# Routed experts: 32 padded expert pairs one by one, against 24 full tiles with all gathers first

## The chip, the cores and the metric

One core of one Trainium2 chip runs the whole program. The metric is the time of one execution on the device in microseconds (us); the lower it is, the better.

## The reference

Four residual steps on x of 4 batches x 1024 tokens x 128 channels, each on a layer-normed x: softmax attention with 16 heads, a mixture of experts, an attention without softmax, and the same mixture of experts again. The change lies in the mixture of experts:

```python
E, K, H, F = (64, 6, 128, 64)
CAP = 2 * ((256 * K + E - 1) // E)              # 48
scores = sigmoid(x @ router_weight.T)           # 4096 tokens x 64 experts
_, top_idx = top_k(scores + expert_bias, K)
top_scores = take_along_axis(scores, top_idx, axis=1)
probs = top_scores / (sum(top_scores) + 1e-20)
...                                             # token_of, sorted_e: (token, expert) pairs in order of expert
valid = pos < CAP                               # only an expert's first 48 tokens count
xs = zeros(E * CAP + 1, h).at[slot].set(x[token_of])[:-1].reshape(E, CAP, h)
hmid = gelu(einsum('ech,ehf->ecf', xs, w1))
y = einsum('ecf,efh->ech', hmid, w2)
out = zeros(t, h).at[token_of].add(y[slot] * pair_w)
shared = gelu(x @ sw1.T) @ sw2.T
return out + shared
```

So each layer of experts works on 64 x 48 = 3072 slots, whatever the routing. The same w1 and w2 serve both layers.

## The kernel before, in words

`build` runs `attention_a`, then `experts` (layer 0), `attention_b` and `experts` (layer 1). Each part is one or more blocks; at the end of a block all engines meet. POOL issues the indirect DMAs (gathers and scatters by a list of row numbers); SP issues all other DMAs, on one queue.

`experts` has three blocks.

- `router` (L752): per batch g, POOL normalises x into `xn` (L951), SP stores it into the HBM `table` (L836), PE and ACT make scores, DVE marks the six best experts (L974 to L999) and POOL makes the weights (L962), which SP stores beside the rows (L838). POOL's normalisation of batch g + 2 waits for the store of batch g and stands ahead of the weights of batch g in POOL's program. Then DVE picks each expert's first 48 tokens by rounds of `max` and `match_replace` (L1017, L1018, L1022, L1023), PE turns the list (L905), and DVE makes `gather_idx` and `scatter_idx` (L1029 to L1035). Beside this PE and ACT do the shared expert.
- `routed` (L1038): 32 pairs (expert m and expert m + 32), each in its own tile of 128 rows, of which 2 x 48 are filled and 2 x 16 are padding. Per pair POOL copies a column of the index tables (L1092, L1104), gathers 128 rows of `table` (L1095), PE transposes them (L1123), multiplies by w1 (L1136), ACT applies gelu, PE multiplies by w2 (L1143), DVE scales by the router's weight (L1175), and POOL adds the rows to `zbuf` in HBM by a scatter (L1111). A token can be in both experts of a pair, so the two halves of a tile go to two planes of `zbuf`, ZR rows apart. One semaphore, `scattered`, counts the scatters, and each scatter waits until the one before it has landed. SP loads w1 and w2 of four pairs per round (L1086, L1087). All engines run loops of 8 rounds by 4 pairs.
- `combine` (L1180): SP loads both planes (L1199), DVE and POOL add them and the shared expert's output to x.

POOL's routed loop in its core, L1102 to L1114:

```python
for u in range(R):
    m = R * j + u
    nc.gpsimd.tensor_copy(si[u][:, :], scatter_idx[:, ds(m, 1)]).then_inc(idx_ready, 1)
    pool.wait_ge(y_scaled, 2 * m + 1)
    gather((m + AHEAD) % HE, (u + AHEAD) % R, 2 * m + AHEAD + 2)
    if u:
        pool.wait_ge(scattered, 16 * m)
    pool.wait_ge(y_scaled, 2 * m + 3)
    nc.gpsimd.indirect_dma_start(out=zb, ..., in_=ys[u % 2][:, :], compute_op=ALU.add).then_inc(scattered, 16)
pool.wait_ge(scattered, 16 * R * (j + 1))
```

## Time and profile before

| What | Value |
|---|---|
| Runs of the kernel before | 1918.04, 1917.84 and 1913.06 us, median 1917.84 us |
| Span of the profiled execution | 1916.2 us (its time outside the span is not told; the median is 1.6 us above it) |
| PE / DVE / ACT / POOL busy | 78% / 57% / 46% / 41% of the span |
| `attention_a` | from 0 to about 1257 us |
| Layer 0: router, routed, combine | 1257.0 to 1349.4, to 1518.3, to 1549.0 us |
| `attention_b` | to 1628.0 us |
| Layer 1: router, routed, combine | to 1718.3, to 1888.3, to 1916.2 us |
| DMA, mean over the span | 39 GB/s |

The boundaries are where the last operation of one block and the first of the next stand in the timeline. Busy shares are averages over stages with different limits, so a stage is read by itself: what its busiest engine does, what that engine waits for, and how long one turn of its loop takes. The granted TensorE clock is a share of full speed, 2.4 GHz; 0.50 is 1.2 GHz. For an indirect DMA the row's duration is POOL's own work on it; its landing is told separately.

### The profile page before, as it was taken

Reading aid. Unit: us, or ns where it says so; the run is one execution under the profiler, and the core shown is the slowest. Engines: PE = TensorE matmul, PEld = TensorE weight load, DVE = VectorE, ACT = ScalarE, POOL = GpSimd, SP = SyncE. Lnnn points to the kernel's source line nnn. Section 1 sums busy time; section 2 is a strip of 40 time slices with the busy share of each in tenths; the row PEclk is TensorE's granted clock in tenths of the full one; section 3 lists DMA queues with packets and bytes.
Section 4 is the critical chain, followed back from the end, with each engine's and each line's share of the span. In section 5 each row is a group of like instructions: output and inputs, shape, how many; then the busy total and the mean of one; then the engine's idle time right before and its main releaser. Section 6 shows DMA issues by size and latency. Waiting matters only on the chain. (4 is left out here: it accounts for less than half of the span.)

```text
span 1916.2 us, 38148 instructions
## 1 busy us (share of the span) xinstructions
PE 1487.7 (78%) x11790; PEld 1114.1 (58%) x11790; DVE 1099.6 (57%) x2200; ACT 874.2 (46%) x1922; POOL 791.3 (41%) x596
## 2 busy tenths in 40 slices
PE   4899999999999999999999999957333157473330
PEld 2677777777777777777777777745111035441110
DVE  5557666766765766676676666669322265682213
ACT  3466666666666666666666666613000012220000
POOL 2534533443453443344345344421456420305654
PEclk7899999999999999999999999977555579585555
DMA  7100000000000000000000000021233500303335
GB/s 238 38 17 15 15 30 15 15 30 15 15 23 22 15 15 30 15 15 30 15 15 16 29 15 15 15 57 38 49 67 56 112 16 1 90 20 56 67 55 143
DMA packets 93693, 74.59 MB, mean 39 GB/s; under 512 B 16160, under 2 KB 86144, under 8 KB 93408
## 3 DMA queue, kind: packets, MB, share of 16 engines
q1 hardware_dynamic: 81088, 63.17, 11.0%
q0 software_dynamic: 12576, 11.08, 4.2%
q8 instruction: 13, 0.21, 0.0%
q14 instruction: 16, 0.13, 0.0%
HBM read 36.21 MB, written 21.23 MB: 30 GB/s over the span
## 5 line engine op out<-in xcount | busy, mean ns | idle before, releaser
L579 ACT ACTIVATE probs<-S,negmax 128x640 f32<-128x640 f32 (+7 forms) x512 | 379.5, 741 | 348.0 <-DVE negmax L666 332.6
L666 DVE TENSOR_REDUCE negmax<-S 128x1 f32<-128x640 f32 (+7 forms) x512 | 385.9, 754 | 262.0 <-PE S L425 256.7
L718 POOL TENSOR_TENSOR KL<-KT,KH 64x1024 fp32r<-64x1024 f32 x132 | 323.9, 2454 | 105.8 <-ACT KH L538 90.6
L442 PE MATMUL TP<-ident,probs 128*128 128x128 f32 x2320 | 355.9, 281 | 8.5 <-ACT PT L555 7.9
L442 PEld LDWEIGHTS TP<-ident,probs 128*128 128x128 f32 x2320 | 257.2, 141 | 157.9 <-issue 143.8
L455 PE MATMUL O<-PT,V 128*64 128x128 f32 x4668 | 313.1, 279 | 0.0
L422 PE MATMUL S<-KH,Q 128*128 128x512 f32 (+3 forms) x768 | 302.2, 393 | 11.0 <-POOL KL L718 11.0
L711 POOL TENSOR_TENSOR Q<-QT,Q 64x1024 fp32r<-64x1024 f32 x66 | 156.6, 2372 | 363.3 <-ACT Q L538 339.5
L643 DVE COPY PT<-TP 128x512 f32<-128x512 f32 (+3 forms) x386 | 203.2, 554 | 151.8 <-PE TP L442 148.4
L455 PEld LDWEIGHTS O<-PT,V 128*64 128x64 f32 x4668 | 250.9, 137 | 20.5 <-issue 5.5
L422 PE MATMUL S<-KL,Q 128*128 128x512 f32 (+3 forms) x768 | 256.2, 346 | 0.0
L555 ACT ACTIVATE PT<-TP 128x512 f32<-128x512 f32 (+3 forms) x386 | 173.4, 485 | 74.2 <-PE TP L442 74.2
L1175 DVE TENSOR_SCALAR ys_f<-yq_f,rows_f 64x128 f32<-64x128 f32 x128 | 44.7, 350 | 235.2 <-POOL gi_f L1092 149.2
L1123 PE MATMUL tg_f<-ident,rows_f 128*128 128x128 f32 x66 | 31.3, 475 | 182.9 <-DMA rows_f<-table,gi_f 182.9
L422 PEld LDWEIGHTS S<-KH,Q 128*128 128x128 f32 x768 | 147.7, 192 | 24.9 <-issue 12.6
L422 PEld LDWEIGHTS S<-KL,Q 128*128 128x128 f32 x768 | 146.8, 191 | 10.9
L387 PE MATMUL G<-xb,wqk 128*128 128x512 f32 x264 | 147.1, 640 | 3.7 <-PEq L158 1.5
L1155 ACT ACTIVATE hid_f<-hq_f 128x64 f32<-128x64 f32 x64 | 14.3, 223 | 292.2 <-PE hq_f L1136 292.2
L725 POOL COPY rinv_wide<-rinv 128x1024 f32<-128x1024 f32 x33 | 34.3, 1041 | 241.5 <-DVE rinv L655 241.5
L1123 PEld LDWEIGHTS tg_f<-ident,rows_f 128*128 128x128 f32 x66 | 12.0, 182 | 208.1 <-DMA rows_f<-table,gi_f 206.8
L1111 POOL DMA_INDIRECT zbuf<-ys_f,si_f x64 | 102.1, 1595 | 41.7 <-issue 24.9
L425 PE MATMUL S<-causal,ident_bf 128*128 128x128 bf16 x512 | 118.3, 231 | 0.0
(154 smaller groups left out, 2003.7 us busy)
## 6 DMA issues: line engine op xcount, KB each, us to landing
xb<-XT SPq DMA_DIRECT2D x32, 512.0 KB, 3.2
zbuf<-zero_tile SPq DMA_DIRECT2D x16, 528.0 KB, 5.6
w_f<-w_in SPq DMA_DIRECT2D x128, 64.0 KB, 2.2
z_f<-zbuf SPq DMA_DIRECT2D x16, 512.0 KB, 7.2
wqk<-wqk_in SPq DMA_DIRECT2D x32, 128.0 KB, 2.0
table<-xn_f SPq DMA_DIRECT2D x8, 512.0 KB, 4.0
wu<-wu_in SPq DMA_DIRECT2D x33, 64.0 KB, 2.7
X<-x_in SPq DMA_DIRECT2D x4, 512.0 KB, 5.7
```

Of the source, the lines that this page charges most:

```text
L387: last = nc.tensor.matmul(G[:, :], wqk[:, par, "qk".index(kind), :], xb[:, par, cols], start=True, stop=True)
L422: nc.tensor.matmul(S[h][:, a * P:b * P], Q2[:, u, h, i * P:(i + 1) * P], part[:, u, h, a * P:b * P], start=part is KH, stop=part is KL and ...
L425: nc.tensor.matmul(S[h][:, i * P:(i + 1) * P], ident_bf[:, :], causal[:, :], start=False, stop=True).then_inc(scores_ready, 1)
L442: last = nc.tensor.transpose(TP[n % 2][:, (k - a) * P:(k - a + 1) * P], probs[:, h, pi % 2, k * P:(k + 1) * P], ident[:, :])
L455: last = nc.tensor.matmul(O[OWN[h], (pi % GT) * P:(pi % GT + 1) * P], V[:, pu, k, h * HD:(h + 1) * HD], PT[:, h, pi % 2, k * P:(k + 1) * P ...
L555: nc.scalar.activation(PT[:, 1, pi % 2, a * P:b * P], TP[(m + r) % 2][:, 0:(b - a) * P], ACT.Copy).then_inc(pt_act, 1)
L579: nc.scalar.activation(probs[:, h, i % 2, 0:w], S[h][:, 0:w], ACT.Exp, bias=negmax[:, i % 2, h:h + 1], accum_out=rowsum[:, u, i, h:h + 1]) ...
L643: nc.vector.tensor_copy(PT[:, 0, pi % 2, a * P:b * P], TP[r % 2][:, 0:(b - a) * P])\
L666: nc.vector.tensor_reduce(out=negmax[:, i % 2, h:h + 1], in_=S[h][:, 0:(i + 1) * P], op=ALU.max, axis=AX.X, negate=True).then_inc(max_read ...
L711: nc.gpsimd.tensor_tensor(Q2[OTHER[h], par, h, :], QT[OWN[h], :], Q2[OWN[h], par, h, :].bitcast(F32), ALU.subtract).then_inc(q_split, 1)
L718: nc.gpsimd.tensor_tensor(KL[rows, par, h, :], KT[OWN[h], :], KH[OWN[h], par, h, :].bitcast(F32), ALU.subtract).then_inc(k_split, 1)
L1111: nc.gpsimd.indirect_dma_start(out=zb, out_offset=bass.IndirectOffsetOnAxis(ap=si[u][:, 0:1], axis=0), in_=ys[u % 2][:, :], in_offset=None ...
```

## The change

The 3072 slots are laid into 24 tiles of 128 in order of expert, so that three tiles hold eight experts (four of the lower 32, four of the upper 32) and no row is padding. `routed` has no loops: POOL issues all 24 gathers first, into 24 buffers and straight from columns of `gather_idx`, then the 24 scatters. Tile t goes to plane t % 2 with a semaphore of its own, and a scatter waits for the scatter two before it. A token that occurs more than once in a tile is summed by a product with a 0/1 matrix (`same`), and all but its first occurrence go to spare rows; DVE makes this matrix and the destinations at the start of `routed`. PE, ACT and DVE work in eight groups of three tiles. w1 and w2 are loaded whole (32 x 128 x 128 floats each) by SP in layer 0's router and kept in SBUF. Four small constant tables (`picks`) are made by POOL at the start of the program. Because more semaphores are held, SP clears spent ones: 44 in layer 0's router, 58 in `attention_b`.

```diff
@@ router, SP
             sp.dma_start(sw2[:, :, :], sw2_in.rearrange("(k p) c -> p k c", p=P)).then_inc(rest_loaded, 16)
+            for used in old:
+                sp.sem_clear(used)
+            if weights_of:
+                w1, w2, w1_in, w2_in = weights_of
+                sp.dma_start(w1[:, :, :], w1_in.rearrange("m c f -> c m f")).then_inc(w_loaded, 16)
+                sp.dma_start(w2[:, :, :], w2_in.rearrange("m f c -> f m c")).then_inc(w_loaded, 16)
             for g in range(B):
                 sp.wait_ge(normed, (g + 1) * BT)
                 sp.dma_start(tab[:, g * BT:(g + 1) * BT, 0:C], xn[:, g % 2, :, :]).then_inc(xn_stored[g % 2], 16)
@@ router, PE and DVE at the end
-            nc.tensor.transpose(st[:, 0:HE], spread[:, :], ident[0:HE, 0:HE]).then_inc(mask_turned, 1)
+            nc.tensor.transpose(st[0:CAP, 0:E], merged[:, :], ident[0:E, 0:E]).then_inc(mask_turned, 1)
+            pe.wait_ge(keys_ready, B + 2)
+            for r in range(GT3):
+                last = nc.tensor.matmul(st[:, (r + 1) * E:(r + 2) * E], picks.row_of[:, r, :], merged_t[:, :],
+                                        start=True, stop=True)
...
-                link(nc.vector.match_replace(keys[:, :], first[:, r * 8:(r + 1) * 8], keys[:, :], -1.0))
+                if r + 1 < CAP // 8:
+                    link(nc.vector.match_replace(keys[:, :], first[:, r * 8:(r + 1) * 8], keys[:, :], -1.0))
...
-            link(nc.vector.memset(spread[:, :], 0.0))
-            link(nc.vector.tensor_copy(spread[:, 0:CAP], merged[0:HE, :]))
-            nc.vector.tensor_copy(spread[:, HD:HD + CAP], merged[HE:, :]).then_inc(keys_ready, 1)
...
+            nc.vector.tensor_copy(merged_t[:, :], st[0:CAP, 0:E]).then_inc(keys_ready, 1)
+            for r in range(GT3):
+                ins = nc.vector.tensor_tensor(picked[:, r, :, :, :], st[...], picks.expert_of[...], ALU.mult)
+            link(nc.vector.tensor_reduce(out=slot_key[...], in_=picked[...], op=ALU.add, axis=AX.X))
...
-            link(nc.vector.tensor_scalar(spare[:, :], slot_key[:, :], 0.0, offs[:, HE:], ALU.is_equal, ALU.mult))
-            link(nc.vector.tensor_tensor(spare2[:, :], spare[:, :], offs[:, 0:HE], ALU.add))
-            link(nc.vector.tensor_tensor(scatter_idx[:, :], spare2[:, :], slot_tok[:, :], ALU.add))
@@ routed, POOL (the loop over pairs is gone)
+            for t in range(TILES):
+                nc.gpsimd.indirect_dma_start(out=rows[:, t, :], out_offset=None, in_=table,
+                                             in_offset=bass.IndirectOffsetOnAxis(ap=gather_idx[:, t:t + 1], axis=0))\
+                    .then_inc(gathered[t // GT3], 16)
+            pool.wait_ge(idx_ready, 1)
+            for t in range(TILES):
+                pool.wait_ge(sums_ready, t // GT3 + 1)
+                if t >= 2:
+                    pool.wait_ge(scattered[t % 2], 16 * (t // 2))
+                nc.gpsimd.indirect_dma_start(out=zb, out_offset=bass.IndirectOffsetOnAxis(ap=scatter_idx[:, t:t + 1], axis=0),
+                                             in_=sums[:, t, :], in_offset=None, compute_op=ALU.add)\
+                    .then_inc(scattered[t % 2], 16)
@@ routed, PE (turn: 3 transposes; first_product: 8 products; second_product: 7; add_repeats: 3 by same)
+            for g in range(EG + 2):
+                if g < EG:
+                    turn(g)
+                if 0 <= g - 1 < EG:
+                    first_product(g - 1)
+                if g >= 2:
+                    second_product(g - 2)
+                    add_repeats(g - 2)
@@ routed, DVE
+            for q in range(Q):
+                nc.vector.tensor_tensor(same[:, ts, :], mq[q % 2][...], slot_tok[...], ALU.is_equal)
+            for k in range(GT3):
+                link(nc.vector.tensor_tensor(before[:, :, :], same[:, ts, :], picks.earlier[...], ALU.mult))
+                link(nc.vector.tensor_reduce(out=repeats[:, ts], in_=before[:, :, :], op=ALU.add, axis=AX.X))
...
+            nc.vector.tensor_tensor(scatter_idx[:, :], moved[:, :], away[:, :], ALU.add).then_inc(idx_ready, 1)
+            for g in range(EG):
+                dve.wait_ge(gathered[g], 16 * GT3)
...
+                nc.vector.tensor_tensor(ys[:, g % 2, :, :], yq[g % 2][...], weight[...], ALU.mult).then_inc(y_scaled, 1)
@@ routed, SP (the 64 loads per layer are gone)
-                    sp.dma_start(w1[:, u, :], w1_in[ds(m, 1)].rearrange("a p c -> (a p) c")).then_inc(w_loaded[u], 16)
-                    sp.dma_start(w2[:, u, :], w2_in[ds(m, 1)].rearrange("a p c -> (a p) c")).then_inc(w_loaded[u], 16)
```

How the instructions stand now, at the two places where they moved most. On POOL, in `routed`, one pair of the loop before (`si_f` and `gi_f` are the copied index columns, `rows_f` the gathered rows, `zbuf` the scatter's target; the register rows belong to the loop's addresses):

```order
L1104 COPY si_f<-scatter_idx_f 128x1
L1105 ISA
L1092 ISA [waits y_scaled_f0]
L1092 COPY gi_f<-gather_idx_f 128x1
L1093 REGISTER_ALU
L1095 DMA rows_f<-table,gi_f 128x192 [waits idx_ready_f0]
L1108 REGISTER_ALU
L1109 REGISTER_ALU [waits scattered_f0]
L1111 DMA zbuf<-ys_f,si_f 8448x128 [waits y_scaled_f0]
```

Now, from the block's start:

```order
L1147 UNCONDITIONAL_BRANCH [waits barrier_Pool_Activation_PE_DVE_SP_gather]
L1150 DMA rows_f<-table,gather_idx_f 128x192 x24
L1158 DMA zbuf<-sums_f,scatter_idx_f 8448x128 [waits sums_ready_f0,idx_ready_f0]
L1158 DMA zbuf<-sums_f,scatter_idx_f 8448x128 [waits sums_ready_f0]
L1158 DMA zbuf<-sums_f,scatter_idx_f 8448x128 [waits scattered0_f0,sums_ready_f0]
L1158 DMA zbuf<-sums_f,scatter_idx_f 8448x128 [waits scattered1_f0,sums_ready_f0]
L1158 DMA zbuf<-sums_f,scatter_idx_f 8448x128 [waits scattered0_f0,sums_ready_f0]
```

A gather and a scatter stood in turns, each behind a copy; now the gathers stand together with no wait between them, and a scatter waits for the scatter two before it. Eighteen more scatters follow in the same way.

On SP, in layer 0's router, before (`sw_f` is the shared expert's weights, `table` the HBM table that is gathered from):

```order
L832 DMA sw_f<-sw_in 128x256
L833 DMA sw_f<-sw_in 128x2x128
L836 DMA table<-xn_f 128x8x128 [waits normed_f0]
L838 DMA table<-weights_f 128x8x64 [waits weights_ready_f0]
L836 DMA table<-xn_f 128x8x128 [waits normed_f0]
```

Now (`w` is w1, then w2; the ISA rows are the semaphore clears):

```order
L868 DMA sw_f<-sw_in 128x256
L869 DMA sw_f<-sw_in 128x2x128
L871 ISA x44
L874 DMA w<-w_in 128x32x128
L875 DMA w<-w_in 128x32x128
L878 DMA table<-xn_f 128x8x128 [waits normed_f0]
L880 DMA table<-weights_f 128x8x64 [waits weights_ready_f0]
L878 DMA table<-xn_f 128x8x128 [waits normed_f0]
```

The clears and the two whole weight loads stand ahead of the first table store; in layer 1's router nothing was added there.

## Rows read from the trace of the kernel before

**Rows 1.** Stretches: length, PE, PEld, DVE, ACT, POOL busy, PEclk, DMA share, GB/s.

```profile
1349.40:1518.30 168.90, 50.99 (x289) 25.80 (x289) 32.03 (x98) 7.35 (x34) 97.37 (x134) 0.50 0.33 58
...
1549.00:1628.00 79.00, 59.16 (x336) 45.72 (x336) 40.52 (x133) 20.46 (x40) 9.55 (x6) 0.94 0.02 5
...
1718.30:1888.30 170.00, 50.99 (x289) 25.77 (x289) 32.01 (x97) 7.34 (x33) 97.19 (x134) 0.50 0.33 57
...
1326.00:1346.00 20.00, 18.50 (x109) 13.53 (x108) 19.38 (x27) 8.96 (x12) 0.00 (x0) 1.00 0.00 0
1300.00:1306.00 6.00, 4.67 (x24) 4.31 (x24) 2.50 (x6) 2.22 (x3) 1.04 (x1) 0.50 0.66 187
```

**Rows 2.** Timeline, POOL at the routed stage's start: start, duration, what [idle before <-releaser].

```profile
1351.03 1.17 POOL L1095 DMA_INDIRECT rows_f<-table,gi_f  x1 [0.90 <-POOL gi_f L1092]
...
1353.18 0.99 POOL L1095 DMA_INDIRECT rows_f<-table,gi_f  x1 [0.77 <-POOL gi_f L1092]
```

**Rows 3.** Groups by line, 1349 to 1519 us: count | busy, mean ns | idle before.

```profile
L1111 POOL DMA_INDIRECT zbuf<-ys_f,si_f x32 | 51.0, 1595 | 20.1 <-issue 11.9 <-DMA zbuf<-ys_f,si_f 5.9 <-DVE ys_f L1175 2.3
L1095 POOL DMA_INDIRECT rows_f<-table,gi_f x35 | 35.2, 1005 | 26.8 <-POOL gi_f L1092 21.3 <-DVE ys_f L1175 5.5
```

**Rows 4.** Timeline, POOL, one gather and the four scatters of a round.

```profile
1379.84 1.00 POOL L1095 DMA_INDIRECT rows_f<-table,gi_f  x1 [0.78 <-DVE ys_f L1175]
1381.15 1.59 POOL L1111 DMA_INDIRECT zbuf<-ys_f,si_f  x1 [0.30 <-issue]
...
1385.32 1.60 POOL L1111 DMA_INDIRECT zbuf<-ys_f,si_f  x1 [0.49 <-issue]
...
1389.38 1.59 POOL L1111 DMA_INDIRECT zbuf<-ys_f,si_f  x1 [0.39 <-issue]
...
1393.77 1.59 POOL L1111 DMA_INDIRECT zbuf<-ys_f,si_f  x1 [0.71 <-issue]
```

**Rows 5.** DMA issues, 1349 to 1519 us: count, median us to landing.

```profile
zbuf<-ys_f,si_f POOLq DMA_INDIRECT x32, 3.4
```

**Rows 6.** Timeline, last scatter and first reload of each layer, POOL and SP.

```profile
1508.64 1.59 POOL L1111 DMA_INDIRECT zbuf<-ys_f,si_f  x1 [0.38 <-issue]
...
1518.27 4.29 SPq L1199 DMA_DIRECT2D z_f<-zbuf  x4
...
1878.71 1.60 POOL L1111 DMA_INDIRECT zbuf<-ys_f,si_f  x1 [0.59 <-issue]
1888.29 2.29 SPq L1199 DMA_DIRECT2D z_f<-zbuf  x3
```

**Rows 7.** Groups by line, 1257 to 1910 us: two of DVE in the router.

```profile
L1018 DVE MATCH_REPLACE8 keys_f<-first_f,keys_f 128x2048 f32<-128x2048 f32 x12 | 27.3, 2275 | 0.0
...
L974 DVE TENSOR_TENSOR biased_f<-scores_f,eb_f 128x512 f32<-128x512 f32 x8 | 5.5, 683 | 21.9 <-ACT scores_f L923 21.9
```

**Rows 8.** Timeline, PE: 16 products in the scores, 16 in the shared expert.

```profile
1300.99 3.67 PE L862 MATMUL lg_f<-rw_f,XT 128*128 128x64 f32 x16 [1.11 <-ACT XT L914]
...
1328.54 1.95 PE L901 MATMUL so_f<-sw_f,hidden_f 128*128 128x128 f32 x16
```

**Rows 9.** Timeline, table stores on SP, normalisations and weights on POOL, first router.

```profile
1273.22 0.47 SPq L836 DMA_DIRECT2D table<-xn_f  x1
...
1288.60 0.57 SPq L836 DMA_DIRECT2D table<-xn_f  x1
...
1280.23 3.95 POOL L951 TENSOR_SCALAR xn_f<-X,rstd,shift 128x128 f32<-128x128 f32 x8 [3.65 <-DMA table<-xn_f]
1287.12 1.04 POOL L962 TENSOR_TENSOR weights_f<-chosen_f,total_f 128x512 f32<-128x512 f32 x1 [2.94 <-DVE total_f L999]
1292.77 5.08 POOL L951 TENSOR_SCALAR xn_f<-X,rstd,shift 128x128 f32<-128x128 f32 x8 [4.61 <-DMA table<-xn_f]
```

**Rows 10.** DMA view, 1518 to 1545 us in 40 slices: GB/s while zbuf is reloaded.

```profile
GB/s 0 5 148 154 312 347 320 296 291 291 290 291 289 291 288 291 291 291 291 291 287 291 290 249 31 0 0 0 0 0 0 0 0 0 0 0 0 0 0 0
```

**Rows 11.** Timeline, POOL's first work after its clearing of buffers, start of the program.

```profile
19.17 1.13 POOL L202 COPY xb<-XT 128x1024 f32<-128x1024 f32 x1 [12.12 <-ACT XT L192]
```

More of the change, by code:

```diff
@@ L3 @@
 from contextlib import ExitStack
+from dataclasses import dataclass
+from typing import Any
 F32 = mybir.dt.float32
@@ L734, in _, with experts @@
             widen(NP)
-def experts(nc, X, XT, mean_var, rstd, shift, ident, rw_in, eb_in, w1_in, w2_in, sw1_in, sw2_in,
-            keyrow_in, offs_in, table, zbuf, layer, out):
+def experts(nc, X, XT, mean_var, rstd, shift, ident, rw_in, eb_in, w1_in, w2_in, w1, w2, picks, sw1_in, sw2_in,
+            keyrow_in, offs_in, table, zbuf, layer, out, spent):
     tag = f"f{layer}"
-    layernorm(nc, X, mean_var, rstd, shift, tag)
+    old = spent[:]
+    spent.clear()
+    layernorm(nc, X, mean_var, rstd, shift, tag, spent)
     ctx = ExitStack()
@@ L1089, in _ @@
         @block.gpsimd
         def _(pool):
-            def gather(m, u, done):
-                nc.gpsimd.tensor_copy(gi[u][:, :], gather_idx[:, ds(m, 1)]).then_inc(idx_ready, 1)
-                pool.wait_ge(idx_ready, done)
-                pool.nop(nofuse=True)
-                nc.gpsimd.indirect_dma_start(out=rows[u][:, :], out_offset=None, in_=table,
-                                             in_offset=bass.IndirectOffsetOnAxis(ap=gi[u][:, 0:1], axis=0))\
-                    .then_inc(gathered[u], 16)
@@ new lines, in _, with turn @@
+            for q in range(Q):
+                if q >= 2:
+                    pe.wait_ge(same_found, q - 1)
+                for k in range(GT):
+                    t = q * GT + k
+                    last = nc.tensor.transpose(mq[q % 2][:, k * P:(k + 1) * P],
+                                               slot_tok[:, t:t + 1].to_broadcast([P, P]), ident[:, :])
+                last.then_inc(toks_spread, 1)
+            def turn(g):
+                if g >= 2:
+                    pe.wait_ge(xs_copied, g - 1)
+                pe.wait_ge(gathered[g], 16 * GT3)
+                for r in range(GT3):
+                    last = nc.tensor.transpose(tg[g % 2][:, r * P:(r + 1) * P], rows[:, g * GT3 + r, 0:C], ident[:, :])
+                last.then_inc(rows_turned, 1)
@@ new lines, in add_repeats @@
+            def add_repeats(g):
+                pe.wait_ge(y_scaled, g + 1)
+                pe.wait_ge(same_found, Q)
+                if g >= 2:
+                    pe.wait_ge(sums_ready, g - 1)
+                for r in range(GT3):
+                    last = nc.tensor.matmul(mq[g % 2][:, r * P:(r + 1) * P], same[:, g * GT3 + r, :], ys[:, g % 2, r, :],
+                                            start=True, stop=True)
+                last.then_inc(y_summed, 1)
+            for g in range(EG + 2):
[3 more added lines that the diff above has]
+                    first_product(g - 1)
+                if g >= 2:
+                    second_product(g - 2)
+                    add_repeats(g - 2)
@@ L1179, in combine @@
-def combine(nc, X, zb, shared_out, mean_var, rstd, shift, out, tag):
+            nc.vector.memset(hid[:, :, :, :, :], 0.0).then_inc(hid_cleared, 1)
+            for q in range(Q):
+                dve.wait_ge(toks_spread, q + 1)
+                ts = slice(q * GT, (q + 1) * GT)
+                nc.vector.tensor_tensor(same[:, ts, :], mq[q % 2][:, :].rearrange("p (t j) -> p t j", t=GT),
+                                        slot_tok[:, ts].unsqueeze(2).to_broadcast([P, GT, P]), ALU.is_equal)\
+                    .then_inc(same_found, 1)
@@ L1296, in _ @@
                 sp.dma_start(dst[:, :], src).then_inc(loaded, 16)
+            for used in spent:
+                sp.sem_clear(used)
         @block.gpsimd
```

335 lines of the change are left out of this document (197 added, 138 removed).

## The prediction

> **What bounds the kernel now.** I first cut the span into stretches. The two routed stages take 168.9 and 170.0 us [rows 1], 338.9 us of 1916.2, and in neither is an engine that computes the limit: PE is busy for 51 us of 169, DVE for 32, while POOL has 97. So I read POOL there. Its 35 gathers and 32 scatters cost 1.0 and 1.6 us of its own time [rows 3], 86 us in all; the rest of a turn is what stands between them. Inside a round a scatter starts 4.17, 4.06 and 4.39 us after the one before it (starts at 1381.15, 1385.32, 1389.38 and 1393.77) [rows 4], while the scatters' median time to landing is 3.4 us [rows 5] and each waits for its predecessor to land. The routed stage is thus bound by a chain: scatter, landing, next scatter. The last place to read is the stage's end: from the last scatter's start to the first reload of zbuf 9.6 us pass, in both layers (1508.64 to 1518.27, 1878.71 to 1888.29) [rows 6].
>
> **The change, part by part.** The sum is made against the profiled execution's span, 1916.2 us. The median of the runs stands 1.6 us above it; I add that at the end.
>
> *Routed stage.* The chain now has these links.
>
> - Entry. The first gather started 1.6 us after the stage's start, at 1351.03 [rows 1, 2], with a copy of 0.2 us ahead of it, which goes: 1.4 us.
> - 24 gathers in a row. One costs POOL 1.0 us. From a gather to the next indirect DMA with nothing but address work between, the trace shows 1.31 us (1379.84 to 1381.15) [rows 4]. I take this: 24 x 1.31 = 31.4 us to the first scatter. Below, 24 x 1.00 = 24.0 us; above, the pitch with a copy and a wait between, 2.15 us [rows 2], 51.6 us. The new gathers have neither copy nor wait, so the true value lies near 1.31 or under it.
> - 23 steps between 24 scatters. Each waits for the one two before, so two are in flight and a step is half of the old chain: 4.21 us (mean of the three) / 2 = 2.10 us, or 48.3 us. A step can't be below POOL's own 1.59 + 0.30 us [rows 4] = 1.89, 43.5 us; if each takes the slowest old step, 4.39 / 2, it is 50.5 us.
> - Exit, as before: 9.6 us.
>
> Together 1.4 + 31.4 + 48.3 + 9.6 = 90.7 us per layer, 181.4 for two; the gain is 338.9 - 181.4 = **157.5 us**.
>
> The Trainium skill, page "DMA: Bandwidth & Descriptors", section "Anatomy of one DMA — SWDGE (gpsimd) path", gives a DMA from POOL a fixed 2.0 us plus its bytes over 436 GB/s, about 2.2 us for a scatter of 64 KB (an estimate by that page). By it the step would sit at the floor of 1.89 us and the time would be 10 us lower; the median landing of 3.4 us speaks against it, and decides.
>
> What has to hide under this chain: DVE's work on the destinations, six operations on 128 x 512 and three pairs on 128 x 1024 (as 683 ns per 512 columns [rows 7], 4.1 + 8.2 us) and some seven small ones, about 14 us. It must be done when the last gather is issued, at 31 us; if gathers cost only 1.0 us it still is. PE has 3 + 16 + 14 + 6 = 39 passes per group of three tiles (a product in fp32 counts two). At 2.4 GHz a pass costs 0.122 us (16 in 1.95, at a granted clock of 1.00) [rows 1, 8], so 4.8 us, plus about 0.9 us of waiting for DVE's scaling: 5.7 us, less than the 6.3 us of three scatters. The first group's sums come some 25 us after the first gather (nine gathers, a landing, one group's passes at 1.2 GHz), also before they are needed. I count the compute at nothing; without that cover see the third rival.
>
> The 128 small weight loads go. They ran on SP beside the chain; I give them nothing. The waits at the end of the eight old rounds are inside the 338.9.
>
> *Router's tail, both layers.* One pass over the keys goes, 2.3 us [rows 7], and some eight small operations; as many small ones come, with two more hand-overs to PE. I take -1.6 us per layer, between -2.3 and +0.7: **-3.2 us**.
>
> *Layer 0's router: weights ahead of the table.* Two loads of 2.1 MB now stand on SP's queue ahead of the first table store. Reloading zbuf has the same 512-byte pieces and runs at some 290 GB/s [rows 10], so 4.19 MB takes 14.5 us. Before, the store was issued at 1273.22 and POOL's third normalisation, which waits for it, started at 1280.23 [rows 9]; now that is 1294.7. Behind it in POOL's program stand the weights of batch 0, for which DVE waits in batch 1, and SP before its second store of rows. So: 1294.7 + 3.95 + 1.04 = 1299.7, then SP's two stores and the landing as before from the end of the weights (1287.12 + 1.04 = 1288.16) to 1292.77, 4.6 us, gives 1304.3 for the fourth normalisation, 11.6 us later than 1292.77. Everything after it (scores, masks, selection, the shared expert, which PE takes last) shifts with it: **+11.6 us**. Bounds: 0, if the loads let the store pass, and 14.5 + 2.6, if the 44 clears (0.06 us each, an estimate) delay the loads too. Most of the clears hide behind the loads that are already in the queue.
>
> *Start of the program.* POOL makes four small tables after its clearings; it then idled for 12.12 us [rows 11]. A few microseconds fit: 0. The clears in `attention_b` stand behind all of SP's loads there: 0. Attention itself is untouched.
>
> **Sum.** 1916.2 - 157.5 - 3.2 + 11.6 = 1767.1 us; with 1.6 us around it **1769 us**, 0.92 of the median.
>
> **The rivals.**
>
> 1. *DVE shuts POOL out of the gathers.* For: POOL and DVE have not been at work on large SBUF operands at once in the old routed stage, so its 1.0 us per gather says little. Against: gathers beside DVE's small copies kept that 1.0 us. If no gather moves while DVE works on the destinations, 14 us per layer are added: 1769 + 28 = 1797 us. The Trainium skill, page "SBUF — State Buffer", section "SBUF: two separate sides", says that GpSimd can't write a DMA's descriptors while DVE holds the port pair that they share; no run so far shows it on these gathers. By that rule it is 1797 us.
> 2. *Scatters still land one by one* (the change doesn't do what it says). They share one software queue; if the second's landing only starts after the first's, a step stays 4.21 us. Added: 2 x 23 x 2.11 = 97 us, 1866 us. Against: gathers and scatters were in flight together and the DMA engines were busy a third of the time [rows 1].
> 3. *PE binds at 1.2 GHz.* The clock granted in the routed stages was 0.50 [rows 1]. A pass at that clock costs 0.23 us (16 in 3.67) [rows 8], a group 39 x 0.23 + 0.9 = 9.8 us. The last group's sums are wanted 31.4 + 21 x 2.10 = 75.5 us after the first gather and come at 25 + 7 x 9.8 - 5 = 88.6 (the last two turns lack 22 passes): 13 us per layer, 1795 us. It decides from 7.2 us a group. For: that clock. Against: PE was then idle for 70% of the time; with 75% busy in `attention_b` the clock was 0.94 [rows 1], and the groups follow on one another.
> 4. *All at the lower bounds*: gathers at 1.0, steps at 1.89, stores not delayed: 1769 - 2 x (7.4 + 4.8) - 11.6 = 1733 us.
> 5. *Slower: two adding scatters in flight hold each other up.* Each reads and writes rows of zbuf. The gain of 149 us in the span is used up when a step is 149 / 46 = 3.2 us longer than 2.10, so at 5.3 us, that is 10.7 us from a scatter to the second after it, against 4.21 now. At 6.5 us a step it would be 1769 + 46 x 4.4 = 1971 us. Nothing in the trace comes near such landings.
>
> **How the numbers follow.** The forecast (with its bounds, 1745 to 1810) has 0.58, the rivals in their order 0.10, 0.09, 0.12, 0.08 and 0.03. The range 1735 to 1810 us takes in the forecast, rivals 1 and 3, most of what lies between the forecast and rival 4, and the upper bound of the gathers (24 x 0.84 = 20 us per layer, 1809); it leaves out rivals 2 and 5 and a part of 4, some 0.16. A measurement of this kernel can tell about 0.3%, 6 us, from no change. All cases but the last are faster by more: faster 0.96, same 0.01, slower 0.03.
>
> **What would show it.** In the profile after: routed stages of some 91 us; gathers about 1.3 us apart; scatters about 2.1 us apart, each ended by the landing of the one two before; the third normalisation of the first router some 14 us later, and none in the second. Gathers that start late while DVE multiplies show rival 1, steps of 4 us rival 2, scatters that wait for ACT's sums rival 3. The prediction fails if two steps take longer than one old scatter chain, 4.2 us, or if the stage's end, which I carry over unexplained, is not 9.6 us.

## The result, and the profile after

The changed kernel takes 1760.03 us (median of 4 runs, 1757.68 to 1760.76) against 1917.92 us of the kernel before beside it: a ratio of 0.918, 95% interval 0.916 to 0.919. The profiled execution took 1760.68 us with a span of 1758.9 us. The forecast was 1769 us, with a range of 1735 to 1810: 9 us too long, with the time inside the range.

Cut into stretches the execution looks like this (columns as in [rows 1]; router, routed stage, reload with layer norm, and `attention_b` of the first layer, then router and routed stage of the second):

```profile
1268.50:1357.30 88.80, 58.54 (x299) 45.98 (x299) 59.24 (x171) 23.46 (x29) 19.00 (x36) 0.68 0.37 99
1357.30:1446.10 88.80, 39.26 (x336) 26.78 (x336) 20.07 (x45) 12.82 (x33) 61.46 (x48) 0.70 0.32 45
1446.10:1476.80 30.70, 0.00 (x0) 0.00 (x0) 21.27 (x75) 1.51 (x2) 12.54 (x5) 0.50 0.55 137
1476.80:1555.10 78.30, 58.87 (x336) 45.33 (x336) 40.50 (x133) 20.48 (x40) 9.52 (x6) 0.94 0.02 6
1565.40:1642.90 77.50, 59.01 (x299) 46.12 (x299) 59.35 (x171) 23.46 (x29) 20.21 (x36) 0.70 0.23 59
1642.90:1731.30 88.40, 56.84 (x336) 37.53 (x336) 20.42 (x45) 13.26 (x33) 61.02 (x48) 0.52 0.32 45
```

The two routed stages take 88.8 and 88.4 us where they took 168.9 and 170.0 [rows 1]. POOL is now busy for 61 us of 89, with 48 indirect DMAs instead of 67; no other engine is as busy there, though PE comes near it in the second layer (56.84 us), of which more below. The routers differ, 88.8 us in the first layer against 77.5 in the second. `attention_b` is nearly what it was (78.3 against 79.0 us).

POOL's program in the first routed stage, as its timeline shows it (start, duration, what, [idle before <-releaser]): the two gathers around the one long one, the last gather, scatters at the start and the end, and SP's first reload behind them.

```profile
1362.64 0.96 POOL L1150 DMA_INDIRECT rows_f<-table,gather_idx_f  x1 [0.30 <-issue]
1363.90 1.91 POOL L1150 DMA_INDIRECT rows_f<-table,gather_idx_f  x1 [0.30 <-issue]
1366.12 0.96 POOL L1150 DMA_INDIRECT rows_f<-table,gather_idx_f  x1 [0.30 <-issue]
...
1388.79 0.96 POOL L1150 DMA_INDIRECT rows_f<-table,gather_idx_f  x1 [0.30 <-issue]
1390.05 1.63 POOL L1158 DMA_INDIRECT zbuf<-sums_f,scatter_idx_f  x1 [0.30 <-issue]
1391.99 1.55 POOL L1158 DMA_INDIRECT zbuf<-sums_f,scatter_idx_f  x1 [0.30 <-issue]
1394.32 1.54 POOL L1158 DMA_INDIRECT zbuf<-sums_f,scatter_idx_f  x1 [0.78 <-DMA zbuf<-sums_f,scatter_idx_f]
...
1438.29 1.55 POOL L1158 DMA_INDIRECT zbuf<-sums_f,scatter_idx_f  x1 [0.41 <-issue]
...
1446.09 1.00 SPq L1321 DMA_DIRECT2D z_f<-zbuf  x2
```

Gathers follow one another in 1.26 us (1362.64 to 1363.90), 31.45 us in all from the first, at 1358.60, to the first scatter. The 23 steps from 1390.05 to 1438.29 take 48.24 us, 2.10 us each; where the idle time is over POOL's own 0.30 us, the landing of the scatter two before ends it in most cases. The row names that landing for a few scatters only and calls the others "issue"; but by the landing times in the trace 38 of the 44 scatters that wait for one start 0.73 or 0.74 us after it. From the last scatter's start to the reload 7.80 us pass.

In the first router, table stores and loads on SP and the third and fourth normalisation on POOL (against [rows 9]):

```profile
1275.35 0.82 SPq L874 DMA_DIRECT2D w<-w_in  x1
1276.63 5.12 SPq L875 DMA_DIRECT2D w<-w_in  x1
1281.81 7.04 SPq L878 DMA_DIRECT2D table<-xn_f  x1
```

```profile
1294.58 3.48 POOL L1000 TENSOR_SCALAR xn_f<-X,rstd,shift 128x128 f32<-128x128 f32 x8 [18.99 <-DMA table<-xn_f]
...
1303.65 4.39 POOL L1000 TENSOR_SCALAR xn_f<-X,rstd,shift 128x128 f32<-128x128 f32 x8 [4.59 <-DMA table<-xn_f]
```

The first table store is issued at 1281.81 and not at 1273.22, and keeps SP for 7.04 us, because the loads fill the queue before it. POOL idles for 18.99 us until that store has read its buffer. The third and fourth normalisations come 14.4 and 10.9 us later than before.

### The profile page after: what moved, and what is told of

The parts are those of the page before. It is cut to its first block and busy times, and to the rows that moved or that the text cites. A ratio compares the mean times of both kernels' runs of the same rounds, so it can differ in the third digit from the quotient of the medians.

```text
span 1758.9 us, 36739 instructions
## 1 busy us (share of the span) xinstructions
PE 1485.0 (84%) x11896; PEld 1129.9 (64%) x11896; DVE 1070.8 (61%) x2084; ACT 886.3 (50%) x1922; POOL 721.0 (41%) x432
## 5 line engine op out<-in xcount | busy, mean ns | idle before, releaser
L613 ACT ACTIVATION_READ_ACCUMULATOR probs<-S,negmax 128x1 f32 x512 | 99.6, 194 | 0.0
L459 PEld LDWEIGHTS S<-causal,ident_bf 128*128 128x128 bf16 x512 | 49.3, 96 | 61.6 <-issue 55.9
L1158 POOL DMA_INDIRECT zbuf<-sums_f,scatter_idx_f x48 | 74.7, 1556 | 25.6 <-issue 18.6
L1150 POOL DMA_INDIRECT rows_f<-table,gather_idx_f x48 | 47.8, 996 | 82.0 <-SPq L1097 68.0
L428 PE MATMUL G<-wv,xb 128*128 (+1 forms) x528 | 75.2, 286 | 1.4 <-ACT KT L553 0.7
```

What stands on the lines that cost most here:

```text
L428: last = nc.tensor.matmul(G[:, k * P:(k + 1) * P], xb[:, par, t * P:(t + 1) * P], wv[:, n, :], start=True, stop=True)
L459: nc.tensor.matmul(S[h][:, i * P:(i + 1) * P], ident_bf[:, :], causal[:, :], start=False, stop=True).then_inc(scores_ready, 1)
L613: nc.scalar.activation(probs[:, h, i % 2, 0:w], S[h][:, 0:w], ACT.Exp, bias=negmax[:, i % 2, h:h + 1], accum_out=rowsum[:, u, i, h:h + 1]) ...
```

## Experiments

Each ratio below is to the kernel before on the same chip. The changed kernel was run again, on the chip on which the late loads, the gathers between the scatters and SP's wait were measured:

> The changed kernel as it stands, on the chip of the three kernels beside it, so that small differences are read against it: 1760 us, ratio to the kernel before 0.918; between last scatter and first reload of zbuf 7.8 us, first gather to last scatter 79.7 us in the first layer.

Measured: 1755.65 us, ratio 0.9173 (0.9157 to 0.9190); 79.4 us from first gather to last scatter, 7.71 us to the reload. This is the base for small differences; one thousandth of the ratio is 1.9 us. Its five runs lie between 1750.36 and 1760.59 us, so effects of a few us are read from the traces and not from the times.

**One scatter in flight.**

```diff
-                if t >= 2:
-                    pool.wait_ge(scattered[t % 2], 16 * (t // 2))
+                if t >= 1:
+                    pool.wait_ge(scattered[(t - 1) % 2], 16 * ((t + 1) // 2))
```

> Each scatter waits for the one right before it, so one is in flight; everything else is as in the changed kernel. Theory (a step is the scatter's own chain, 4.2 us, divided by the number in flight): steps of 4.2 us instead of 2.09, 23 x 2.11 = 48.5 us more per layer, 97 in all, some 1853 us on this chip, ratio 0.97: two in flight are worth 97 of the 157 us, fewer turns and no ends of rounds the rest. Rival (the old step also held work of the rounds, POOL's index copies and DVE): a step here is shorter, at 3.3 + 0.3 us after issue some 3.6 us, and the time 1825 us. Rival (a gather in the old queue delayed it; the chain alone is below 3 us): under 1800 us.

Measured: 1850.44 us, ratio 0.9666 (0.9651 to 0.9681). POOL's timeline, and the landing times of all 48 scatters from the view of their line:

```profile
1391.19 1.55 POOL L1158 DMA_INDIRECT zbuf<-sums_f,scatter_idx_f  x1 [2.54 <-DMA zbuf<-sums_f,scatter_idx_f]
1395.34 1.54 POOL L1158 DMA_INDIRECT zbuf<-sums_f,scatter_idx_f  x1 [2.60 <-DMA zbuf<-sums_f,scatter_idx_f]
...
DMA to landing us min/median/max: 3.2/3.3/3.5
```

The 23 steps take 92.7 and 92.0 us, 4.03 and 4.00 each: POOL's 1.55 us, then 2.5 us of waiting for the landing. That is 44 to 45 us more per layer in the trace, 89 in all, and 94 by the ratios. The theory holds; the step is 4.0 and not 4.2 us, so something in the old loop had added some 0.2 us to each; what, no run separates. By the landing times it is 3.3 us to the landing and 0.73 us from there to the next scatter's start. What is left of the stage's gain, 162 - 89 = 73 us, comes from eight scatters and eleven gathers fewer per layer and from the ends of the rounds; no run separates these.

**Four planes.** The next stage reloads two of them, so half of the results are left out.

```diff
-    zbuf = [nc.dram_tensor(f"zbuf{n}", (2 * ZR, C), F32).ap() for n in range(2)]
+    zbuf = [nc.dram_tensor(f"zbuf{n}", (4 * ZR, C), F32).ap() for n in range(2)]
...
-                nc.gpsimd.iota(picks.plane_of[:, :], [[0, TILES // 2], [ZR, 2]], ...)
+                nc.gpsimd.iota(picks.plane_of[:, :], [[0, TILES // 4], [ZR, 4]], ...)
...
-                if t >= 2:
-                    pool.wait_ge(scattered[t % 2], 16 * (t // 2))
+                if t >= 4:
+                    pool.wait_ge(scattered[t % 4], 16 * (t // 4))
```

> Scatters go to four planes in turn and wait for the fourth before them; zbuf has four planes, all cleared, and the next stage still reloads only the first two, so half of the tiles' results are left out of the sum. Theory (a step of 2.09 us is half of a 4.2 us landing chain, and POOL's own work is the next limit): steps of POOL's 1.55 + 0.30 = 1.86 us, idle time before every scatter 0.30 us, 23 x 0.23 = 5.3 us less per layer. Rival (landings go one after another in the queue, each some 2.1 us): steps stay 2.09 us. Rival (scatters in flight hold each other up): steps above 2.09 us. Clearing 8.7 MB more may cost something in the first stage, so the routed stages decide and not the time.

Measured: 1750.52 us, ratio 0.9130 (0.9114 to 0.9145). POOL's timeline:

```profile
1397.79 1.55 POOL L1158 DMA_INDIRECT zbuf<-sums_f,scatter_idx_f  x1 [0.30 <-issue]
1399.64 1.54 POOL L1158 DMA_INDIRECT zbuf<-sums_f,scatter_idx_f  x1 [0.30 <-issue]
1401.49 1.55 POOL L1158 DMA_INDIRECT zbuf<-sums_f,scatter_idx_f  x1 [0.30 <-issue]
```

Steps are 1.86 us in both layers (42.79 and 42.86 us for 23, 5.5 less than with two planes), and the median landing stays at 3.3 us. So up to what POOL can issue the landings overlap without getting longer, and with two planes the landing is the bound, by 0.24 us a step. The Trainium skill, page "DMA: Bandwidth & Descriptors", section "Anatomy of one DMA — SWDGE (gpsimd) path", gives a DMA 2.0 us plus its bytes; by an estimate from that page two planes would be at this floor already. The trace disagrees: 3.2 us is the shortest landing, and with two planes the step is 2.10.

**Expert weights loaded behind the last table store.**

```diff
             for used in old:
                 sp.sem_clear(used)
-            if weights_of:
-                w1, w2, w1_in, w2_in = weights_of
-                sp.dma_start(w1[:, :, :], ...).then_inc(w_loaded, 16)
-                sp.dma_start(w2[:, :, :], ...).then_inc(w_loaded, 16)
             for g in range(B):
                 ...
                 sp.dma_start(tab[...], weights[:, g % 2, :, :]).then_inc(w_stored[g % 2], 16)
+            if weights_of:
+                w1, w2, w1_in, w2_in = weights_of
+                sp.dma_start(w1[:, :, :], ...).then_inc(w_loaded, 16)
+                sp.dma_start(w2[:, :, :], ...).then_inc(w_loaded, 16)
```

> The two loads of the expert weights are issued on SP behind the last store of the table in the first router. Theory (they hold up the first table store, and everything behind it shifts): the third normalisation starts 14 us earlier, at some 1280 us; the first router gets 11 us shorter, 77.5 instead of 88.8 us; the time falls by 11 us to 1749 us. Rival (the delay has another cause, such as the semaphore clears or the index tables): the first router stays at 88 us and the time at 1760. Rival (the loads are needed or waited for where they now stand): the router's end moves out, 1755 to 1760 us.

Measured: 1746.2 us, ratio 0.9134 (0.9122 to 0.9147), 9.5 us under the changed kernel's median on this chip and 7.5 by the ratios, against 11 expected; the size is read from the stretch. The stretch of the first router, and POOL's third normalisation in it:

```profile
1268.90:1346.30 77.40, 58.84 (x299) 46.14 (x299) 59.38 (x171) 23.46 (x29) 20.03 (x36) 0.70 0.42 113
```

```profile
1279.54 3.95 POOL L1000 TENSOR_SCALAR xn_f<-X,rstd,shift 128x128 f32<-128x128 f32 x8 [3.65 <-DMA table<-xn_f]
```

The first router now takes 77.4 us, as the second does, and POOL waits 3.65 us for the store, as in [rows 9]. So the delay was the two loads' place in SP's queue; the semaphore clears still stand there, and cost nothing that shows.

**Gathers between the scatters.** 18 ahead, the others one behind each pair of scatters.

```diff
-            for t in range(TILES):
+            for t in range(18):
                 nc.gpsimd.indirect_dma_start(out=rows[:, t, :], ...).then_inc(gathered[t // GT3], 16)
             ...
                     .then_inc(scattered[t % 2], 16)
+                if t % 2 and 18 + t // 2 < TILES:
+                    gather(18 + t // 2)
```

> 18 gathers ahead, the last 6 one behind each of the first six pairs of scatters. Theory (steps are set by the landing of the scatter two before, 4.2 us a pair, and POOL has 0.4 us to spare in a pair): the first scatter starts after 18 x 1.26 = 22.7 us instead of 31; a pair with a gather takes 2 x 1.86 + 1.26 = 4.98 us instead of 4.2, so 6 x 1.26 - 6 x 0.78 = 2.9 us per layer are gained, 5.8 in all, 1754 us. Rival (a gather in the same software queue holds up the landings behind it): a pair takes 4.2 + 1.26 us or more, nothing is gained, 1760 us or above. Rival (the first sums are not there at 22.7 us): the first scatter waits for ACT and the gain is smaller.

Measured: 1761.25 us, ratio 0.9203 (0.9189 to 0.9217): not faster, and 5.7 us slower by ratios whose intervals just touch. POOL's timeline, a pair with its gather, and the place where the gain went:

```profile
1392.22 1.02 POOL L1151 DMA_INDIRECT rows_f<-table,gather_idx_f  x1 [0.30 <-issue]
1393.54 1.57 POOL L1162 DMA_INDIRECT zbuf<-sums_f,scatter_idx_f  x1 [0.30 <-issue]
1395.41 1.54 POOL L1162 DMA_INDIRECT zbuf<-sums_f,scatter_idx_f  x1 [0.30 <-issue]
...
1417.69 1.55 POOL L1162 DMA_INDIRECT zbuf<-sums_f,scatter_idx_f  x1 [0.49 <-issue]
1423.35 1.55 POOL L1162 DMA_INDIRECT zbuf<-sums_f,scatter_idx_f  x1 [4.11 <-ACT sums_f L1240]
```

The pairs behave as the theory has it: POOL is never idle beyond 0.30 us, and a pair with a gather takes 5.07 us (six of them from 1383.33 to 1413.77). But the sixteenth scatter waits 4.11 us for ACT's sums of group 5. PE's program turns the rows of group 7 before it makes the second product of group 5, and the last gather was issued only at 1412.45. From first gather to last scatter it is 80.1 us instead of 79.4. None of the three expectations named this wait: a look-ahead in one engine's program order fixes how far ahead another must be. The routed stages are 0.7 and 0.9 us longer, and the two profiled executions differ by 1.7 us (spans of 1760.6 and 1758.9), so the traces show no more than that. The rest of the 5.7 us lies in executions without a profile.

**SP waits for the last landings, at the start of the next stage.**

```diff
@@ routed, POOL
-            for u in range(2):
-                pool.wait_ge(scattered[u], 16 * TILES // 2)
@@ combine, SP
+                for u in range(2):
+                    sp.wait_ge(scattered[u], 16 * TILES // 2)
                 for c in range(B):
```

> POOL no longer waits for the last two landings at the end of the routed stage; SP does, at the start of the next stage, right before it reloads zbuf. Theory (of the 7.8 us from the last scatter's start to the reload 3.3 are the landing and the rest is POOL's wait, the barrier of the engines and their entry into the next stage, which now run beside the landing): 2 to 3.5 us less per layer, 4 to 7 in all, 1753 to 1756 us. Rival (the tail is a property of the landing itself, or POOL's stage end waits for its queue anyway): 7.8 us stay, 1760 us.

Measured: 1753.99 us, ratio 0.9177 (0.9165 to 0.9190). The end of the first routed stage in the timeline:

```profile
1436.03 1.55 POOL L1158 DMA_INDIRECT zbuf<-sums_f,scatter_idx_f  x1 [0.40 <-issue]
1441.82 1.28 ACT L165 ACT_TABLE_LOAD   x1 [30.74 <-PEq L1098]
1441.87 7.56 SPq L1321 DMA_DIRECT2D z_f<-zbuf  x6
```

The stage's end shrinks from 7.8 us to 5.84 and 5.82, 1.9 us per layer, just short of what was expected, and the stretch behind it is not longer (30.6 us to `attention_b`). ACT's table load, the first work of the next stage on that engine, still starts only with the reload. So SP's wait isn't what ends last: the hand-over of the engines does. It takes 4.2 to 4.5 us from the end of POOL's work or wait: here from the end of POOL's part of the scatter (1436.03 + 1.55 = 1437.58) to 1441.82, in the changed kernel from the landing (1438.29 + 3.3 = 1441.6) to 1446.09. The edit lets it start before the landing, and does not put it beside the landing as a whole, since it begins only when POOL's own part of the scatter is done. What it consists of is told below, under the exit. In the ratio alone the gain doesn't show: 0.0004 more than the changed kernel, with half widths of 0.0012 and 0.0016; together with the late loads, below, it does.

**Busy DVE.** Five more instructions on DVE ahead of the `before` products, whose result nothing reads.

```diff
             dve.wait_ge(same_found, Q)
+            for k in range(5):
+                if tag == "f0":
+                    link(nc.vector.tensor_tensor(spare[:, :, :], same[:, 0:2 * EG, :], ..., ALU.mult))
+                else:
+                    link(nc.vector.tensor_copy(spare[:, :, :], same[:, 0:2 * EG, :]))
```

> DVE does extra work during the gathers, whose result nothing reads: in the first layer five multiplications of 128 x 2048 with both operands in SBUF (about 2.45 us each), in the second five fp32 copies of 128 x 2048 from SBUF to SBUF. Theory (a gather that comes to its descriptors while such an instruction of DVE runs is held until it ends and needs 0.83 us more, as the two stretched gathers did: 1365.81 against the product's end at 1364.98, 1652.04 against 1651.20): one gather per instruction, so five multiplications let pass 5 gathers in 12.4 us instead of 9.8, 6 us more to the last gather in the first layer; in the second the same with the copies' length. Rival (the whole work shuts POOL out): 12 us more in the first layer. Rival (the two long gathers had another cause): 31 us from first gather to first scatter in both, as before.

Measured: 1765.87 us, ratio 0.9223 (0.9209 to 0.9237). DVE's and POOL's timelines in the first layer:

```profile
1359.62 11.59 DVE L1274 TENSOR_TENSOR spare_f<-same_f,earlier 128x2048 f32<-128x2048 f32 x5
```

```profile
1359.24 0.95 POOL L1151 DMA_INDIRECT rows_f<-table,gather_idx_f  x1 [0.30 <-issue]
1360.50 2.24 POOL L1151 DMA_INDIRECT rows_f<-table,gather_idx_f  x1 [0.31 <-issue]
1363.04 2.02 POOL L1151 DMA_INDIRECT rows_f<-table,gather_idx_f  x1 [0.30 <-issue]
...
1370.01 2.02 POOL L1151 DMA_INDIRECT rows_f<-table,gather_idx_f  x1 [0.30 <-issue]
1372.34 0.95 POOL L1151 DMA_INDIRECT rows_f<-table,gather_idx_f  x1 [0.30 <-issue]
```

Exactly five gathers are long, and from the second on they come 2.32 us apart, DVE's pitch (11.59 / 5), instead of 1.26. DVE keeps its own 2.29 us each. First gather to first scatter grew to 35.99 us: 4.5 more than in the changed kernel, near the 6 expected, as the products took 2.29 us and not 2.45 and the one long gather of before is among the five. In the second layer the five copies (1.23 us each) made three gathers long, 2.56, 2.22 and 1.66 us, and the stretch 33.94 us. For the products the theory holds, and the two long gathers of the changed kernel are this: every held gather ends 0.82 or 0.83 us after the product that was running when it started. For the copies it holds for the third gather only; the other two end 0.12 us after the second of two copies, and why is open.

**PE's passes twice.** Same result, twice the work of a group.

```diff
-                for r in range(GT3):
+                for r in 2 * list(range(GT3)):
                     last = nc.tensor.transpose(tg[g % 2][:, r * P:(r + 1) * P], ...)
```

The loops of the first product, the second product and the sums are doubled in the same way.

> Every pass of PE that belongs to a group (turning the rows, both products, the sums) is made twice, with the same result; nothing else is changed. In the changed kernel a group took PE's chain 4.37 us at a granted clock of 1.00 and 7.08 us at 0.50, and in both the last sums lay ahead of the scatter that needs them (49 and 69 us after the first gather against 75). Theory (PE's work is free as long as a group takes no more than some 7.3 us, beyond that seven groups' excess is paid): at full clock doubled groups take about 8 us, the scatters wait for ACT and a layer gets 2 to 8 us longer; at half clock they take 13 us and a layer gets 35 us longer. Rival (PE has so much room that doubling costs nothing): routed stages of 87 us, as before.

Measured: 1767.73 us, ratio 0.9228 (0.9208 to 0.9247), 10 us above the changed kernel by the ratios, 6 in the routed stages of the trace. Stretches of the second layer, and two scatters of it:

```profile
1660.00:1680.00 20.00, 18.81 (x158) 13.18 (x154) 2.61 (x12) 3.42 (x9) 15.43 (x16) 0.58 0.34 80
1680.00:1700.00 20.00, 17.87 (x209) 12.97 (x210) 2.48 (x9) 4.24 (x10) 13.27 (x10) 1.00 0.34 32
```

```profile
1691.87 1.55 POOL L1158 DMA_INDIRECT zbuf<-sums_f,scatter_idx_f  x1 [1.70 <-ACT sums_f L1234]
...
1707.14 1.55 POOL L1158 DMA_INDIRECT zbuf<-sums_f,scatter_idx_f  x1 [2.07 <-ACT sums_f L1234]
```

In the first layer, what POOL's scatters waited for between 1350 and 1450 us (total, times, longest):

```profile
POOL zbuf L1158 <- DMA zbuf<-sums_f,scatter_idx_f: 5.8, 5, 1.9
POOL zbuf L1158 <- ACT sums_f L1234: 0.3, 1, 0.3
```

At a granted clock of 1.00 a doubled group takes 7.63 us. From first gather to reload it is 88.64 us in the first layer (1.2 more) and 92.07 in the second (4.9 more). The 1.2 us are not PE's: there two scatters landed late (4.58 and 4.54 us) instead of one, and the sums came at least 1.1 us ahead of the scatters that need them. In the second layer, where the groups started at a clock of 0.58 and the first sums came 3.6 us later (counted from the first gather), four scatters waited 1.5 to 2.1 us for ACT. So the cover is real and finite, but no single figure per group ends it: at 7.63 us it just held where the first sums came 24.4 us after the first gather, and not where they came after 27.9.

**Both shortening edits together**, weights late and SP's wait (the two diffs above):

> Both edits that shortened a stretch together: expert weights loaded behind the last table store, and SP instead of POOL waiting for the last two landings at the start of the next stage. Theory (they act in different stages and add): 9.5 + 2 x 1.9 = 13.3 us less than the changed kernel on this chip, 1742 us, ratio 0.910. Rival (the shorter stage end is paid back by the following stage): 1746 us, as with the weights alone, ratio 0.913.

Measured: 1743.68 us, ratio 0.9099 (0.9087 to 0.9112): 14 us under the changed kernel by the ratios, against 13.3 expected, and 7 under the late loads alone. The trace has both gains (stage ends of 5.84 and 5.83 us, a first router of 77.6). By the ratios alone the two single runs would sum to 7 us, so that they add is shown by the stretches and not by the times.

**And five gathers between the scatters.**

```diff
-            for t in range(18):
+            for t in range(19):
...
-                if t % 2 and 18 + t // 2 < TILES:
-                    gather(18 + t // 2)
+                if t % 2 and 19 + t // 2 < TILES:
+                    gather(19 + t // 2)
```

> The two edits that shortened a stretch, and five gathers between the scatters: 19 ahead, one behind each of the first five pairs. In the earlier run with six, a pair with a gather took 5.06 us instead of 4.17 and the sixteenth scatter waited 4.1 us for ACT, since PE takes the last group's rows before group 5's second product and the last gather came at 53 us. Theory (one gather earlier removes that wait): 5 x (1.26 - 0.89) = 1.9 us less per layer than without gathers between, from first gather to last scatter 75.5 us instead of 77.3, 3.7 us in all, 0.2% of the time and hardly seen in it. Rival (a wait for ACT remains): 77 us or more.

Measured: 1741.85 us, ratio 0.9098 (0.9084 to 0.9112). First gather to last scatter takes 77.28 and 76.70 us, against 77.30 and 77.24 without: nothing in the first layer, where the rival's figure stands although no scatter waited over 0.3 us for ACT, and 0.5 in the second. In each layer one scatter waited longer than the rest for a landing (1.81 us at 1404.60, 1.64 at 1686.44), which takes back what the earlier start gave. With 19 gathers ahead, then, it is the same whether the other five stand first or between.

## Why the prediction was right, and where it was off

Its terms, in us, against the profile after:

| term | predicted | first layer | second layer |
|---|---|---|---|
| entry | 1.4 | 1.3 | 1.2 |
| 24 gathers | 31.4 | 31.45 | 30.96 |
| 23 steps | 48.3 | 48.24 | 48.37 |
| exit | 9.6 | 7.80 | 7.81 |
| routed stage | 90.7 | 88.8 | 88.4 |
| router against before | +10.0, -1.6 | +8.9 | -2.4 |

**Steps.** "Two are in flight and a step is half of the old chain" was the step on which the most hung, and the mechanism holds: one in flight gives 4.0 us, two 2.10, four 1.86. The last is the floor that the prediction had at 1.89. Rival 2 (landings one by one) and rival 5 (scatters hold each other up) are refuted by the same three runs. That 48.3 us was hit within a tenth is in part luck. Half of the chain with one in flight, 4.03 us, is 2.02, or 46.3 us for 23 steps; the old chain of 4.21 us was 0.2 us longer, and in each layer of the profiled execution one late landing (below) gave back some 1.4 and 1.9 us. In six stretches of other runs in which no scatter took over 4 us to land, 23 steps took 45.5 to 46.9 us.

**Gathers.** 24 x 1.31 was forecast. The pitch is 1.26; one gather per layer is long, by 0.95 and 0.49 us, and the first by 0.26 and 0.11, so that the first layer hits 31.4 with small errors of opposite sign.

**Rival 1** named that mechanism and overpriced it. DVE's product ahead of the long gather, and the pair in the second layer, from the timelines of DVE and POOL:

```profile
1363.76 1.22 DVE L1273 TENSOR_TENSOR before_f<-same_f,earlier 128x1024 f32<-128x1024 f32 x1
...
1649.98 1.22 DVE L1273 TENSOR_TENSOR before_f<-same_f,earlier 128x1024 f32<-128x1024 f32 x1
```

```profile
1650.59 1.45 POOL L1150 DMA_INDIRECT rows_f<-table,gather_idx_f  x1 [0.30 <-issue]
```

Both gathers end 0.83 us after the product that they ran into (1365.81 against 1364.98, 1652.04 against 1651.20). The next two products cost nothing: a product and a reduction together take 2.51 us, two gathers 2.52, so that each product begins just after a gather has begun (1366.27 after 1366.12), and the phase is kept. The Trainium skill, page "SBUF — State Buffer", section "SBUF: two separate sides", says that DVE holds the shared ports for one whole instruction, and also with two inputs in SBUF against a GpSimd instruction that reads SBUF. The runs agree with it as far as they test it: gathers that started with up to 0.66 us of an `is_equal` with an operand in PSUM still to run took their usual 0.95 to 0.98 us. One thing the rule would also have, that DVE waits where POOL came first, no run shows: the product at 1366.27 took 1.23 us like the others. The reductions are not tested, since no gather started more than 0.13 us before the end of one. The memset at the stage's start may hold one too: in the second layer of every run of the new stage the first gather takes 1.06 or 1.07 us and ends 0.82 to 0.85 us after it. The prediction charged all of DVE's 14 us. Charged by instruction, three products of 1.22 us per layer come to 3.7 us and not 14.

**The exit** is the step that failed: 9.6 us was carried over unexplained, as the prediction said, and it is 7.8: 3.6 us over both layers, the largest part of the error. The trace shows what it is made of. When the last scatter has landed, POOL runs one DRAIN instruction at the end of its block, and only when that ends do the other engines go on. From the view of the block's line in the first layer, with duration in ns and start: the kernel before, the changed kernel, the run with SP's wait.

```profile
L1041 POOLq DRAIN  x1: 5535/5535/5535, 1512.5 to 1512.5; - x1
...
L1097 POOLq DRAIN  x1: 3986/3986/3986, 1441.9 to 1441.9; - x1
...
L1098 POOLq DRAIN  x1: 5764/5764/5764, 1435.8 to 1435.8; - x1
```

Before, 9.6 us were 3.4 to the landing, 5.5 of DRAIN and 0.7 around it; now 7.8 are 3.3, 4.0 and 0.5. So 1.5 of the 1.8 us are the DRAIN (5.53 and 3.97 us in the second layers). With SP's wait POOL does not wait for the landing first: its DRAIN starts at 1435.8, and ends 4.0 us after POOL's own work on the last scatter. At the ends of other blocks of these three runs, where POOL's last instruction is no DMA, the DRAIN ends within 0.3 us of it or takes under 0.1 us. Both lengths come to 0.083 us per indirect DMA of the stage, 67 before and 48 now. That their number sets the length fits this, but no run changed the number alone.

**The weights ahead of the table.** Predicted: 14.5 us on the third normalisation, 1294.7, and 1304.3 for the fourth. Measured: 1294.58 and 1303.65. The router lost 11.4 us to it (88.8 against 77.4 with late loads), predicted 11.6. The tenth of a microsecond in the first of these times is luck: this router began 1.1 us earlier than the one before (1268.50 against 1269.56), so that the delay within it is 15.4 us.

**The router's tail** gave 2.4 us per layer and not 1.6: 79.9 us before, 77.5 after in the second layer. That is a little past the bound of 2.3.

**Compute at nothing** was right, for less reason than given. The sums rested on 2.4 GHz. In the second layer of the profiled execution the clock was not there; the products of one group in each layer, and ACT's last sums, from the timelines of PE and ACT:

```profile
1391.14 1.87 PE L1202 MATMUL yq_f<-w,hid_f 128*96 128x128 f32 x14
...
1679.89 1.10 PE L1190 MATMUL hq_f<-xs_f,w 128*64 128x48 f32 x16
1680.91 3.12 PE L1202 MATMUL yq_f<-w,hid_f 128*96 128x128 f32 x14
```

```profile
1712.17 0.49 ACT L1234 ACTIVATE sums_f<-mq_f 128x384 f32<-128x384 f32 x1 [4.68 <-PE mq_f L1213]
```

There groups took 7.08 us at a granted clock of 0.50, against 4.37 at 1.00 in the first layer: rival 3's condition, at 1.2 GHz. Its price of 9.8 us a group was too high, since the 16 passes of the first product, 48 columns on weights of 128 x 64, take 1.10 us, 0.07 each, not 0.23. The last sums were there 68.5 us after the first gather, and the scatter that needs them started at 75.3. The prediction had the point at which PE decides at 7.2 us a group; by its own sum, with the 5 us that it takes off for the last turns, it is 7.9 (25 + 7 x 7.9 - 5 = 75.3). The run with doubled passes, at 7.63, paid nothing to PE in the first layer and 4.9 us in the second, where its groups began later.

What is left of the 8.2 us of span: 3.6 from the exits, 1.6 from the tails, 0.7 from entry and gathers, 0.3 from the delay, and 2.0 from stretches that the change doesn't touch: the first router began 1.1 us earlier, `attention_b` was 0.7 us shorter and the last stage 0.3.

## What to carry to other kernels

Price a chain of DMAs by its start-to-start time alone, divide by the number in flight, and stop at the issuing engine's own time per DMA: here 4.0, 2.10, 1.86 us. When bulk loads are added, ask which small store or load stands behind them in the same queue and who waits for it; moving two lines down gave back 11 us of the first router. Before counting work as hidden, state up to what size it stays so: here PE used 7.08 us a group at the lower clock and cost nothing, and at 7.63 the cover held in one layer and was gone in the other. And don't carry over the end of a stage unexplained: here a single DRAIN was half of it.

## What the runs showed of the chip

A DVE instruction with both inputs in SBUF holds a gather that POOL starts while it runs: 2.02 to 2.24 us instead of 0.95, five times out of five. The gather ends 0.82 or 0.83 us after DVE's instruction, and DVE itself loses nothing. That a hold of 0.95 us falls on one gather per layer only is a matter of phase, so a small change of DVE's durations can make it several. Copies of 1.23 us back to back held two gathers longer than one copy, 2.56 and 2.22 us.

POOL's DRAIN behind a stage of 48 indirect DMAs takes 4.0 us even when all of them have landed, 3.97 to 3.99 in both layers of each of the eight runs in which POOL waits for the last landing first; behind 67 it took 5.5.

The same stage of the same kernel ran at a granted clock of 0.50 in one execution (PE busy for 21.2 of 24 us) and of 0.99 in another (16.9 of 24), and 23 steps took 48.4 and 47.4 us: behind a chain of DMAs the clock was worth nearly nothing.

Now and then a scatter lands late: in the changed kernel one per layer, in 4.6 and 5.3 us at the longest instead of 3.3, and behind it POOL idled for 1.9 and 2.4 us. With four planes a landing of 4.6 us cost nothing. Its cause is open.
